# PSUM homes for VectorE's temporaries, 512-wide norms and residual sums on VectorE in a four-layer sandwich kernel

### What does this kernel compute?

```python
def _layernorm(x, axis=-1, eps=1e-05):
    m = jnp.mean(x, axis=axis, keepdims=True)
    v = jnp.var(x, axis=axis, keepdims=True)
    return (x - m) / jnp.sqrt(v + eps)
def _L0_attn_ref(x, gamma, beta, Wqkv, Wout):
    ...
    xn = _layer_norm(x, gamma, beta)
    qkv = (xn @ Wqkv).reshape(B, L, 3, H, HD)
    ...
    q = jax.nn.elu(q) + 1.0
    k = jax.nn.elu(k) + 1.0
    kv = jnp.einsum('bhld,bhle->bhde', k, v)
    qkv_out = jnp.einsum('bhld,bhde->bhle', q, kv)
    denom = jnp.einsum('bhld,bhd->bhl', q, k.sum(axis=2)) + DENOM_EPS
    out = qkv_out / denom[..., None]
    ...
    return residual + out @ Wout
# _L0_ffn_ref, per block of 32
    amax = jnp.max(jnp.abs(xb), axis=-1, keepdims=True)
    e = jnp.floor(jnp.log2(jnp.maximum(amax, TINY)))
    scale = jnp.where(amax > 0, jnp.exp2(e - 2.0), 1.0)
    d = range_scale * jnp.tanh(beta * delta)
    scale = scale * jnp.exp2(d)
    xs = xb / scale
    q = jnp.sign(xs) * _fp4_round(jnp.clip(jnp.abs(xs), 0.0, FP4_MAX))
    ...
# _L1_attn_ref, the recurrence per head
    S = jnp.exp(gt)[..., None] * S + kt[..., None] * vt[..., None, :]
    o = jnp.einsum('bhk,bhkv->bhv', qt, S)
...
x = L0_attn_x
x = x + _layernorm(_L0_attn_ref(_layernorm(x, axis=-1), L0_attn_gamma, L0_attn_beta, L0_attn_Wqkv, L0_attn_Wout), axis=-1)
x = x + _layernorm(_L0_ffn_ref(_layernorm(x, axis=-1), L0_ffn_weight, L0_ffn_bias, L0_ffn_delta_w, L0_ffn_delta_act), axis=-1)
x = x + _layernorm(_L1_attn_ref(_layernorm(x, axis=-1), L1_attn_Wq, ...), axis=-1)
x = x + _layernorm(_L1_ffn_ref(_layernorm(x, axis=-1), L1_ffn_Wq, ...), axis=-1)
```

### What was edited?

Five things change together. Temporaries that only VectorE reads go to PSUM: the centred input and the sums of a norm, the running value of the quantisation, the per-block maxima, the decayed GLA sums, and the output of GLA, which is normed in its bank. A norm is now a subtraction of the mean over the whole 512 (or 256) wide tensor, done before GpSimd's power is awaited, and one multiplication as wide, with the mean and the factor broadcast; the last norm of GLA's tail keeps the old form. The sums x1, x2 and x3 go from GpSimd to VectorE. The exponential feature map takes min(x, 0) from PSUM on VectorE first and then the exponential, in place of the exponential and then a min with 1. LN_EPS comes from a third column of the statistics, by a reduction. The orders in TURNS are new. In the GLA mix, TensorE waits for the finished residual sum, not for a copy of bank 1, before it writes bank 1 for the next unit.

```diff
@@ TURNS: all four strings are new
...
+        ps_f = ps[:, 3:5, :].rearrange("p b (t d) -> p b t d", t=FT)
...
-        mv = sb("mv", [P, FT, 2])
+        mv = sb("mv", [P, FT, 3])
...
+        centred = ps_f[:, 1, :, :]
+        summed = ps_f[:, 0, :, :]
+        amax, pow2 = (ps[:, 3, n * FT * NBLK:(n + 1) * FT * NBLK] for n in range(2))
...
+        out1 = ps[:, 1, 0:UT].rearrange("p (t d) -> p t d", t=T)
...
@@ GpSimd, front and tail
-                yield u, "x1"
-                pool.wait_ge(S["o_norm"], u * 2 + 1)
-                pool.tensor_tensor(x1[:, :, :], xin[:, u % 2, :, :], nrm[:, :, :], ALU.add).then_inc(S["x1_new"], 1)
...
-                pool.tensor_tensor(x3[:, u * FT:(u + 1) * FT, :], x1[:, :, :], nrm[:, :, :], ALU.add)\
-                    .then_inc(S["x2_new"], 1)
...
-                pool.tensor_tensor(x_u, x_u, y[:, :, :], ALU.add).then_inc(S["a3_new"], 1)
...
@@ ScalarE, front
-                after(S["q0"])
-                nc.scalar.activation(fqT[:, :], ps[:, 4, :], ACT.Exp).then_inc(S["e_q"], 1)
+                after(S["phi_in"], 2, 1)
+                nc.scalar.activation(fqT[:, :], fqT[:, :], ACT.Exp).then_inc(S["e_q"], 1)
...
@@ VectorE, norms
-                V.tensor_scalar(var_eps[:, 0:n], mv[:, :, 1], LN_EPS, None, ALU.add).then_inc(variances, 1)
-            def norm_apply(st, u, place, i, src, dst, sem, twice=None):
...
-                for t in range(n):
-                    last = V.tensor_scalar(dst[:, t, :], src[:, t, :], mv[:, t, 0:1], rstd[:, t:t + 1],
-                                           ALU.subtract, ALU.mult)
...
+            def norm_centre(st, place, src, dst):
+                mv = place[1]
+                st.did(V.tensor_tensor(dst, src, mv[:, :, 0:1].broadcast_to(list(src.shape)), ALU.subtract))
+
+            def norm_scale(place, src, dst, again=0):
+                rstd, n = place[3], src.shape[1]
+                return V.tensor_tensor(dst, src, rstd[:, again * n:(again + 1) * n].unsqueeze(2)
+                                       .broadcast_to(list(src.shape)), ALU.mult)
+
+            def layer_norm(st, u, place, i, name, src, mid, dst):
+                rstds, per_unit = place[5:7]
                 norm_stats(st, place, src)
                 yield u, name + "v"
+                norm_variance(st, place)
+                norm_centre(st, place, src, mid)
                 yield u, name + "b"
+                st.need()
+                dve.wait_ge(rstds, u * per_unit + i + 1)
+                st.did(norm_scale(place, mid, dst))
...
@@ VectorE, front
+                V.tensor_scalar(fqT[:, :], ps[:, 4, :], 0.0, None, ALU.min).then_inc(S["phi_in"], 1)
...
+                V.tensor_scalar(flat(fk[:, :, :]), ps[:, 3, :], 0.0, None, ALU.min).then_inc(S["phi_in"], 1)
...
-                did(V.tensor_scalar(fqT[:, :], fqT[:, :], 1.0, None, ALU.min))
...
-                did(V.tensor_tensor(o[:, :, :], tiles(3), a0[:, :, :], ALU.add))
-                need()
-                yield from layer_norm(st, u, place, 1, "ln2", o, nrm, S["o_norm"])
+                did(V.tensor_tensor(summed, summed, a0[:, :, :], ALU.add))
+                need()
+                yield from layer_norm(st, u, place, 1, "ln2", summed, summed, summed)
+                need()
+                V.tensor_tensor(x1[:, :, :], summed, xin[:, u % 2, :, :], ALU.add).then_inc(S["x1_new"], 1)
...
-                for n in quantise(flat(a0[:, :, :]).rearrange("p (n k) -> p n k", k=BLK), xs, mag, FT * NBLK, None,
-                                  need, did, S["xq"]):
+                blocks, exps = (ps[:, n, :].rearrange("p (n k) -> p n k", k=BLK) for n in (4, 3))
+                for n in quantise(blocks, blocks, exps, mag, xs, amax, pow2, None, need, did, S["xq"]):
...
@@ VectorE, gla
-                    V.tensor_tensor(states[:, q, :, :],
-                                    ps[:, 0, 0:3 * P].rearrange("p (n c) -> p n c", c=P),
-                                    ref_step[:, q, :].unsqueeze(2).broadcast_to([P, NCH - 1, P]),
-                                    ALU.mult).then_inc(S["u_sb"], 1)
...
+                    rise = ps[:, 0, 0:3 * P].rearrange("p (n c) -> p n c", c=P)
+                    did(V.tensor_tensor(states[:, q, 0, :], rise[:, 0, :], ref_step[:, q, 0:1].broadcast_to([P, P]),
+                                        ALU.mult))
+                    did(V.tensor_tensor(rise[:, 1:, :], rise[:, 1:, :],
+                                        ref_step[:, q, 1:].unsqueeze(2).broadcast_to([P, NCH - 2, P]), ALU.mult))
+                    for n in range(1, NCH - 1):
                         need()
...
                         last = V.scalar_tensor_tensor(states[:, q, n, :], states[:, q, n - 1, :],
-                                                      ref_step[:, q, n:n + 1], states[:, q, n, :],
-                                                      ALU.mult, ALU.add)
+                                                      ref_step[:, q, n:n + 1], rise[:, n, :], ALU.mult, ALU.add)
...
@@ VectorE, mix and tail
-                V.tensor_scalar(flat(y[:, :, :]), ps[:, 1, 0:UT], 1.0, None, ALU.mult).then_inc(S["y_sb"], 1)
...
-                yield from layer_norm(st, u, place, 0, "ln6", y, y, S["gla_norm"])
+                dve.wait_ge(S["gla_out"], u + 1)
+                yield from layer_norm(st, u, place, 0, "ln6", out1, out1, out1)
+                need()
+                V.tensor_tensor(x_u, out1, x_u, ALU.add).then_inc(S["a3_new"], 1)
...
@@ TensorE, mix
-                        pe.wait_ge(S["y_sb"], u)
+                        pe.wait_ge(S["a3_new"], u)
...
```

More of the change, by code:

```diff
@@ L72 @@
 TILES = N_TOK // P
[L73 to L91, removed]
@@ new lines @@
+TURNS = dict(POOL="FFFFFFGFFGMMMMFFTFTMMGMAAAAAMAATAATAFAFAAGMAMAAAMMANANATAAAFTFAAFMGNAAMAMMAAAANTNNATAAAAFAMAFAANGAAM"
+                  "ANAAMAMAANNATATAFAFAAANNMGMAAAAMAAAAMNATAATAAANNGAAANAMAAAAMAAMAMNAAATAAAATNMANAAAANAMAAAMMNAAAANAAT"
+                  "ATANANAAAAAANAAANAAAAAAAANAAAANANNNN",
+             ACT="FFFFFFFFGGFGFFGFFGGMGGMMGMMGMFMMGGFGMGMGMCMMFGMHMHCFMCHPHXFCPGPPGFXXPXFPPMXPCGXXMXMCGPPMCGPMPXPGMXMX"
+                 "XPPPXCCMPXXFXGPXXGPHPPHXHMPHXCMMFGMPGFMXGPXCGCMXXMPPPXXMFXFCGPXGPFPXPPXXXCFCHHPHMPHXCGPMXGMXPPXPGMMC"
+                 "PCMGXXXMPXCPPPPXMPXPXPXXGFXGCXCHPHPPHPHPMXCMFXXGMPGXPMPGXXCMCGPXMXMXCPPXPXXMPPGXCPXXCHGPPHPHPPHXGCXX"
+                 "GXMXGPPPXGMXMCPCXXPPPMXMCPPXXMXMPXPXMGXPXCPCGXHPHPPHPHXMPCXPXMPMXXCXPXCXPXPMMXPMCPMXPMPXXXPPCXCXHPHP"
+                 "PHPHPPCPPXXXXXCXCXPPPCPXXPXXPPXXCXXCHPPHPHPHPPCXXXXXXPCPXCPXPXPPXPPXPXPXXPXXX",
+             DVE="FFFFFFFFFFFFFFFFFFFFFFFFFFFFFFFFFFFFFFFGFFFGGFGGFGFFGMFGFFMFMFFFFFFFFMFMFGFMFGMGMGFGFGFFFTTGTFGMFFTT"
+                 "MFFTMQQMMGCMMCCGCCCMFGCGCGFGFCFTCTCTGTFMGTCCFMMCTFFQFCMCFQFMFFCCGMCMFGFNCGFCFGFFFMCCFCGFFFGNNTTFTTGM"
+                 "FNGFFMTMFFFMFCFMCCCMCFGCMCNGNTGCFMQGQGFFGNCCCTTFNCTTNFTGCCCGMFCFMTFMCFFNCFCMCMFFFFCGCFMNCMFFCFNQGFQG"
+                 "FFMGCCGNFGCCFNCNCTTCTTCTFGMFGFFFMFMCNCMMCNCTNCQGCCMGMCGQCGMCGNCGCNCCCNTCTGGTTTCMNCCCTMNGNMGCCMQCMCGQ"
+                 "GMGMCNCGMCCCNCNCGCTTTTTGMNMMCCCCCCTNMCMNCQQMNMCMCCCNCCNCCTTTNTTCCCCTNCCCNQCQCNCCCCNCNCCCCCNCCCCCNNNN"
+                 "NNNN",
+             PE="FFFFFFFFFFFGGFGFGFFGFGFGGFGGGMGMGMGMMGMMMMGFMGMGFMGGMGMGGGMFGMGMMGBMBMBMMFMGMBMGBFMBGFGBGBGMMGFXGFMG"
+                "FMXXMGFMGBMXBMGMBXMXGMXMXMGXXGXBGMXXGFMGMGFXBGXMBXGBXMBMMBMFMGMXGXFMGXMBGMFXMGXBGFBMBGXXGMGFMGBXGFMF"
+                "BXXGXBXBMFGBMBXMXGXMXMGXXMMBMGMMBXBGXGBXXGXMGBXGMXMFBGXXXFGMBXGBXBMMBMFMXGMGBMGMBXXBMXGXMGMBXGXXGXMG"
+                "BGXXGMBMXBGXBGXBXBGMGXXMGBXXGXMMMBMGXBGXMXMBXGMXMMGBMXGXXXXMGBGMBXBGMBXMXBMXMXMMBXXXXMXBMBXMMBMXMXBX"
+                "MXXXBMBXBBXBBXXXXXBXBXBXBXXBXXXBBBXBXXXXBXXXXXXXBXXXXXXXB")
@@ L143, in flat @@
             return t.rearrange("p a b -> p (a b)")
+        ps = ctx.enter_context(nc.psum_tensor("ps", [P, 8, 512], F32))
+        ps_f = ps[:, 3:5, :].rearrange("p b (t d) -> p b t d", t=FT)
         ident = sb("ident", [P, P])
@@ L195, in sandwich @@
         v_ones = sb("v_ones", [P, FT, 2, P])
-        o = sb("o", [P, FT, P])
-        fk = o
+        fk = sb("fk", [P, FT, P])
         den = nrm[:, :, :].rearrange("p t d -> p (t d)")
@@ L250, in sandwich @@
         xbn = sb("xbn", [P, 6])
-        xmv = sb("xmv", [P, 2])
+        xmv = sb("xmv", [P, 3])
         x_var = sb("x_var", [P, 1])
@@ L533, in front @@
                 yield u, "phi"
-                after(S["q0"])
-                nc.scalar.activation(fqT[:, :], ps[:, 4, :], ACT.Exp).then_inc(S["e_q"], 1)
+                after(S["phi_in"], 2, 1)
+                nc.scalar.activation(fqT[:, :], fqT[:, :], ACT.Exp).then_inc(S["e_q"], 1)
                 yield u, "phik"
-                after(S["kv_in"])
-                nc.scalar.activation(flat(fk[:, :, :]), ps[:, 3, :], ACT.Exp).then_inc(S["e_kv"], 1)
+                after(S["phi_in"], 2, 2)
```

(152 more changed lines are left out.)

40 lines of the change are left out of this document (9 added, 31 removed).

### What does the profiler show before the change?

The page is one execution under the profiler, slowest core; times in us unless marked ns, Lnnn a source line. Parts: engine busy times, 40 slices in busy tenths (PEclk is TensorE's granted clock), DMA queues, the critical chain, the costliest instruction groups (busy, mean ns, idle before and its releaser), DMA issues.

```text
span 656.0 us, 8719 instructions
## 1 busy us (share of the span) xinstructions
PE 501.9 (77%) x2825; PEld 410.6 (63%) x2825; DVE 473.8 (72%) x1829; ACT 456.5 (70%) x604; POOL 364.2 (56%) x283
## 2 busy tenths in 40 slices
PE   3412977799796795979769989997997797586766
PEld 2311655567674783869557777796786676475555
DVE  5555479787588988895998889767886848376522
ACT  3201325266894866988858887996999578889993
POOL 3012024455347455666767766686579368578671
PEclk9855899999798998898997998998999879788879
DMA  7000000000000000000000000000000000000000
GB/s 210 2 16 0 1 16 1 0 1 0 1 1 0 2 1 0 9 0 1 0 1 1 9 0 2 1 9 1 1 9 0 1 0 9 0 1 9 0 9 8
DMA packets 8127, 5.58 MB, mean 9 GB/s; under 512 B 1665, under 2 KB 7698, under 8 KB 8082
## 3 DMA queue, kind: packets, MB, share of 16 engines
q1 hardware_dynamic: 8082, 5.03, 2.6%
HBM read 3.98 MB, written 1.05 MB: 8 GB/s over the span
## 4 chain that ended last, share of the span: by engine, by line
DVE 37%; PE 31%; issue 13%; POOL 10%; ACT 8%; DMA 1%; SPq 1%; POOLq 0%; DVEq 0%; ACTq 0%
POOL grid L371 6%; PE ps L1144 4%; DVE nrm L850 3%; PE ps L1334 3%; DVE kv_add L990 3%; DVE cand_rest L754 3%; DVE y L850 2%; PE ps L1252 2%; PE ps L1089 2%; ACT grid L512 2%; PE ps L1302 2%; PE ps L1119 2%; DVE att L1007 2%; PE ps L1311 2%; DVE top L749 2%
## 5 line engine op out<-in xcount | busy, mean ns | idle before, releaser
L371 POOL TENSOR_TENSOR grid<-scores 128x1024 f32<-128x1024 f32 x128 | 244.5, 1931 | 31.7 <-PE ps L1144 31.6
L1144 PE MATMUL ps<-ident,grid 128*128 128x128 f32 x1024 | 137.1, 287 | 16.0 <-DVE hT L800 9.3
L512 ACT ACTIVATE grid<-grid,neg_last 128x1024 f32<-128x1024 f32 x128 | 142.5, 1139 | 7.6 <-DVE last_log L771 6.6
L1144 PEld LDWEIGHTS ps<-ident,grid 128*128 128x128 f32 x1024 | 125.7, 150 | 29.8 <-ACT grid L521 16.8
L521 ACT ACTIVATE grid<-grid,last_log 128x1024 f32<-128x1024 f32 x128 | 141.7, 1137 | 0.2
L394 POOL TENSOR_TENSOR rstd<-var_eps,neg_half 128x4 f32<-128x4 f32 (+1 forms) x20 | 23.1, 1157 | 77.4 <-DVE var_eps L836 77.3
L433 POOL TENSOR_TENSOR qs<-qs,rms 128x512 f32<-128x512 f32 x32 | 41.0, 1287 | 28.7 <-ACT rms L630 28.7
L1302 PE MATMUL ps<-att,v_bd 128*128 128x256 f32 x128 | 38.8, 408 | 16.4 <-DVE att L1007 9.5
L1089 PE MATMUL ps<-a3T,w_downT 128*128 128x256 f32 x128 | 37.3, 417 | 14.1 <-ACT gl L482 7.7
L732 DVE MAX8 best<-scores 128x8 f32<-128x32 f32 x256 | 25.3, 176 | 28.8 <-issue 28.8
L1252 PE MATMUL ps<-a2T,w_q 128*128 128x256 f32 x128 | 35.5, 401 | 7.7 <-DVE k_bd L962 5.6
(11 more groups left out here) (190 smaller groups left out, 1075.5 us busy)
## 6 DMA issues: line engine op xcount, KB each, us to landing
xin<-in_L_attn_x SPq DMA_DIRECT2D x4, 256.0 KB, 2.8
out<-x SPq DMA_DIRECT2D x8, 128.0 KB, 1.8
qs<-in_L_attn_Wq SPq DMA_DIRECT2D x1, 512.0 KB
qs<-in_L_attn_Wo SPq DMA_DIRECT2D x1, 512.0 KB
w_downT<-in_L_ffn_W_down SPq DMA_DIRECT2D x1, 512.0 KB, 4.6
w_up<-in_L_ffn_W_up SPq DMA_DIRECT2D x1, 512.0 KB, 5.8
w_qkv<-in_L_attn_Wqkv SPq DMA_DIRECT2D x1, 192.0 KB, 2.9
w_k<-in_L_attn_Wk SPq DMA_DIRECT2D x1, 128.0 KB
```

What stands on the lines that cost most here:

```text
L371: pool.tensor_tensor(grid[:, n % GB, :, :], s[:, 2 * h, :].unsqueeze(2).broadcast_to([P, NS, NS]), s[:, 2 * h + 1, :].unsqueeze(1).broadca ...
L512: nc.scalar.activation(g, g, ACT.Prelu, bias=neg_last[:, k % SLOTS, h:h + 1], alpha=STEEP).then_inc(X["cut_done"], 1)
L1144: last = mm(ps[:, 5 + c // 4, (c % 4) * P:(c % 4 + 1) * P], w[:, c * P:(c + 1) * P], ident[:, :], is_transpose=True, start=(h == 0 and c % ...
```

### What were the times without the change?

| | |
|---|---|
| time, median of 3 runs | 658.58 us (658.34 to 660.38) |
| profiled execution, its own time | 657.74 us |
| its span in the trace | 656.0 us |
| TensorE busy, matmuls | 501.9 us (77%) |
| VectorE busy | 473.8 us (72%) |
| ScalarE busy | 456.5 us (70%) |
| GpSimd busy | 364.2 us (56%) |
| chain that ended last | VectorE 37%, TensorE 31%, issue 13%, GpSimd 10%, ScalarE 8% |

### Did it help?

Run time went down by 8.8%.

The changed kernel takes 602.36 us (600.65 to 605.80, 4 runs) against 659.48 us (658.34 to 665.38): ratio 0.9124, 95% interval 0.9055 to 0.9193, so 57 us or 8.8% faster. The forecast was 642 us, range 629 to 656: the direction was right, the size far too small.

The account below looks back on a forecast made before the run. No engine was taken to bound the kernel alone (chain of waits: VectorE 37%, TensorE 31%). VectorE was to lose some 34 us; half, given as 16 us, came off the kernel, making 642 us, range 629 to 656.

Parts of the forecast that it names:

- VectorE's SBUF instructions are held while GpSimd works: VectorE's norms: SBUF-only instructions held up by GpSimd's, PSUM forms not; the same form takes 343 ns without grids, 856 ns overall.
- The terms: VectorE's forecast savings in the front's norms, decayed sums, quantisation, feature map and GLA's first tail norm: some 34 us of 474.
- The front's norms with their sums: VectorE's norms in the front over four units: from about 45 us to 36 us, with the moved-in sums included.
- The state updates: GLA's 32 decayed sums on VectorE: from 839 ns each to near 350 ns, about 14 us less.
- The quantisation and the feature map: VectorE's work on these two: claimed to fall by about 7 us.
- GLA's first tail norm: First norm of GLA's tail on VectorE: claimed to fall by about 4 us.
- so I take half of the 34 us: Whole kernel: half of VectorE's saved 34 us was to become kernel time, given as 16 us off.
- a tenth of the chain: Chain of waits: the rows the change affects were said to stand in it with roughly a tenth of the span.
- The way to a slower end: GLA mix: bank 1 held until the residual sum ends could delay eight units' next mix some 6 us each; slower 0.12.
- the 672 us: Whole kernel: forecast time if the bank 1 delays came and the gain was gone, about 672 us.

### Why the prediction had the direction right and the size wrong

The main cause of the 57 us: VectorE's instructions on temporaries in SBUF were held until GpSimd's running instruction had ended, and with the temporaries in PSUM they are not. With only these PSUM homes taken back, the changed kernel took 631.2 us, 4.9% under the kernel before instead of 8.8%, and VectorE was busy 36.6 us longer. In the order of work of the kernel before, the homes were worth 6.6% (698.4 against 652.0 us), so they gain in either order.

The second cause is the new order of work. The old code in the new order took 654.4 us, 1.5% under the kernel before. To the changed code the order is worth 7.2%: in the order before it took 652.0 us, 1.7% under. With the two parts that fit that order worst taken back (old feature map, GLA's output copied out of bank 1), it took 633.0 us, 4.8% under.

In the new order the steps add up one behind the other: the order alone 1.5%, then the wide norms, the sums on VectorE and the new feature map 3.5%, then the PSUM homes 4.0%, together 8.8%. What each part is worth depends on the others, as the runs in the order before show.

**VectorE's SBUF instructions are held while GpSimd works: right, and shown.** The forecast read this from one form at 343 ns without grids and 856 ns over the run. With GpSimd's grids cut into halves and nothing else changed, the longest 128-wide norm part fell from 1.95 to 1.14 us, and the kernel before fell from 664.2 to 635.2 us. One by one, each of the 11 state updates (of 32) that took over 0.8 us in the kernel before began inside a GpSimd instruction and ended 0.15 us after it; with one input in PSUM, 18 of 32 began inside a grid and took at most 348 ns. The Trainium skill, page "SBUF — State Buffer", section "SBUF: two separate sides", describes this as an exclusive lock on a port pair that VectorE and GpSimd share, which either holds for a whole instruction while the other "fully blocks"; it names VectorE's 2-port modes and instructions with two SBUF inputs, the latter only against a GpSimd instruction that reads SBUF, as the grids do. No run here shows which mode an instruction used; otherwise the traces agree: a 128-wide tensor_scalar from SBUF to SBUF reached 1947 ns, and a state update with two SBUF tensors 2075 ns, while bn_stats, with one input, stayed between 274 and 290 ns on the same SBUF tile (27 of all 112 began inside a grid), and updates with one input in PSUM between 346 and 349 ns.

**The terms: right where they were made.** The front's norms with their sums were put at 45 to 36 us; the trace has 45.0 to 35.9 (subtractions 13.8, multiplications 16.5, sums 5.6). The state updates were put at 14 us less; they fell by 14.5, of which the split of the multiplication before them took 2.5 back (8.9 to 11.4 us). The quantisation and the feature map were put at 7 us less and fell by 6.1 (42.3 to 36.2), although PSUM costs something where nothing is held: two 512-wide forms that took 422 ns from SBUF to SBUF now take 699 ns each. GLA's first tail norm, with its copy before and its sum after, was put at 4 us less and fell by 4.4 (14.6 to 10.2).

What had no term: the unchanged last norm fell by 8.1 us (14.6 to 6.5), since the new order keeps it clear of grids all but twice in 16 (with nothing but the order changed, its mean fell from 956 to 453 ns). The epsilon's move from a tensor_scalar to a reduction took the 36 small instructions behind bn_aggr in the front and the tail from 10.0 to 5.7 us, since the reductions, at 161 and 157 ns, show no holds. Three groups of the mixture, whose code did not change, fell by 6.2 us (34.5 to 28.3). So VectorE's busy time fell by 51.8 us and not by 34, and these 18 us were not foreseen.

**The step that failed: "so I take half of the 34 us".** The argument was that the affected rows stood in a tenth of the chain and that TensorE and ScalarE would stay as busy. (Half of 34 is 17; the sum took 16.) Measured over the whole change, VectorE's busy time fell by 52 us and the kernel's by 57. Where nothing but the holds was changed, the time moved by 0.7 to 1.4 of VectorE's busy time: 21 us less busy and 29 us less time with the grids in halves, 37 us more busy and about 25 us more time with the homes taken back, 42 us more and 46 us more with the same in the order before. It is no fixed share: the old code in the new order was 25 us less busy for 10 us less time, and the changed code in the order before, with its two new waits, 35 us less for 13 us less. The other engines wait behind VectorE, and that a share of a tenth in the chain did not show: summed over all lines, TensorE sat idle until VectorE released it for 109.5 us before, 68.8 us in the changed kernel and 98.2 us with the grids in halves, and ScalarE until TensorE released it for 144.9, 99.9 and 129.7 us. ScalarE's busy time stayed as forecast (456.5 and 457.8 us), TensorE's fell by 12.0 us, but this says nothing against a gain: neither was full. From 300 to 500 us ScalarE is now busy 97% of the time, where it was 86%. Even the whole 34 us would have given only 625 us; the rest is the 18 us without a term and the step that follows.

**The second step that failed: no term for the new order.** The forecast priced instructions and left the order out. Between the changed code at its best in the order before (4.8% under) and the changed kernel (8.8% under) lie 4.2%, about 26 us, for which the order, the new feature map and the norm in bank 1 stand together. They were not separated further. In the order before the last two cost time: they made 652.0 of 633.0 us.

**The way to a slower end: a real wait, but not here.** The forecast feared that bank 1, held until the residual sum is done, would delay TensorE's next mix by 6 us in each of eight units. That is 48 us, and on 659 us it makes 707; the 672 us that the forecast gave are no sum of its terms. With the changed code in the order before, TensorE did wait 14.9 us in five places for that sum. In the changed order it waited 1.2 us, once, and 8.3 us in four places when the homes were taken back, when the multiplications of that norm took up to 2.06 us.

Whether the sums on VectorE, the wide norms or the new feature map gain anything by themselves was not tried apart. Together and without the homes they depend on the order: in the order before they took 698.4 us, 5.2% over the kernel before; in the new order 631.2 us, 3.5% under the old code in that order (654.4 us).

### What carries over to other kernels?

Look at min, median and max of a VectorE group, not at its mean: a median of 351 ns beside a maximum of 2075 ns, about as long as one GpSimd instruction, points to a hold, and the trace counts it as busy time. To be sure, see whether each long one began inside a GpSimd instruction and ended right after it. Here such holds went away with one operand in PSUM, even where the instruction is no faster by itself (the updates took 351 ns in the median before and 348 after), or shrank when GpSimd's instructions were cut. PSUM costs time where nothing is held (422 ns became 699). Where the order on every engine is fixed, it is to be fitted again after such a change: the new order was worth 1.5% on the old code and 7.2% on the changed code.

### What was unexpected of the hardware?

- Holds scale with GpSimd's instruction, not with VectorE's: an update of 0.35 us took up to 2.08 us beside grids of 1.91 us, and up to 1.21 us beside halves of 1.06 us. It ended 0.15 us after the GpSimd instruction in which it had begun, whatever that one's length.
- It is not only the grids: a GpSimd residual sum of 128x256 made an update of 0.35 us last 0.81 us.
- Tiny instructions are held too: the tensor_scalar that wrote two elements of a variance took 169 ns in the median, 298 ns on average and 1117 ns at most before; the reduction in its place takes 157 ns.
- GpSimd is hardly ever the one that waits: a grid took 1.902 us at least, 1.910 in the median, 2.417 at most, while VectorE's norm parts waited up to 1.6 us.
